# Second attention of a four-layer chain: where its two layer-norm roots are worked out, which bank holds its bias row, and when the exponential's table is asked for

## What was changed

- The aggregation of each group of four tiles moves into the int8 loop of VectorE, seven steps behind a tile's start; the loop's depth grows from 6 to 8.
- In the same loop GpSimd takes both roots of a group by a power operation of four columns: the first root in step t + 7 of the group's last tile t, behind that aggregation, the second in step t + 8 (five operations, each waiting for the one before). VectorE's two chains of Newton steps ahead of the second attention go.
- The second attention's bias row is made in bank 4 instead of bank 7, and TensorE no longer waits for the last tile of x before it.
- ScalarE issues one small exponential right behind the last Silu of the int8 loop.
- The counters of later roots are moved up by four (ROOTED), which alters no order.

```diff
--- before.py
+++ after.py
@@ -32,7 +32,7 @@
 LEAST = 3.0e38
 HIGH_BITS = 0xFFFFF000
 ATT_DEPTH = 8
-QFF_DEPTH = 6
+QFF_DEPTH = 8
 
 
 C_IDENT, C_HEAD, C_VALUE, C_SEQ, C_IOTA, C_ABOVE, C_ROW, C_SPILL, C_TILES, C_FIRST, C_END = 0, 128, 132, 260, 388, 428, 556, 572, 612, 684, 812
@@ -279,6 +279,7 @@
         p_turned, p_copied_act = sem("p_turned"), sem("p_copied_act")
         split_cleared = sem("split_cleared")
         roots_ready, k_spread = sem("roots_ready"), sem("k_spread")
+        twice_rooted = sem("twice_rooted")
         attended, sum_inverted, normed = sem("attended"), sem("sum_inverted"), sem("normed")
         o_turned, o_copied, y_done = sem("o_turned"), sem("o_copied"), sem("y_done")
         x_done = sem("x_done")
@@ -389,6 +390,7 @@
 
                 self.p_y, self.p_qk, self.p_v = (ps[:, 5, 256:384], ps[:, 6, 256:512], p_v) if self.multi else (ps[:, 2, 0:P], ps[:, 3, 0:256], p_v)
                 self.p_oT = ps[:, 1, 0:P]
+                self.p_row = ps[:, 4 if L == 1 else 7, 0:P]
                 self.y_at = (5, 7, 6, 6)[L]
         ATT = [Att(L) for L in range(4)]
 
@@ -448,28 +450,19 @@
                 qff_scales(dve)
                 dve.wait_ge(ctx_all_loaded, 16)
             else:
-                if A.L == 1:
-                    dve.wait_ge(q_stats, TILES)
-                    norm_roots(dve, 0)
-                elif A.L == 2:
+                if A.L == 2:
                     dve.wait_ge(moe_stats, 4)
                     norm_roots(dve, 0, done=(roots_ready, 1))
-                else:
+                elif A.L == 3:
                     norm_roots(dve, 0, done=(roots_ready, 2), tiles=range(HALF))
             dve.wait_ge(row_done, A.L + 1)
-            dve.tensor_scalar(bias_row[:, :], ps[:, 7, 0:P], gates[:, A.L:A.L + 1], None, ALU.mult).then_inc(row_copied, 1)
+            dve.tensor_scalar(bias_row[:, :], A.p_row, gates[:, A.L:A.L + 1], None, ALU.mult).then_inc(row_copied, 1)
             dve.wait_ge(row_copied, A.L + 1)
             if A.multi:
                 heads_vector(dve, A)
                 return
             if A.L == 1:
-
                 dve.wait_ge(ctx_rooted, 2)
-                second = moments[:, 2, :, 1]
-                linked_ln(dve, dve.tensor_tensor(second, moments[:, 0, :, 1], rstd[:, 0, :], ALU.mult))
-                linked_ln(dve, dve.tensor_tensor(second, second, rstd[:, 0, :], ALU.mult))
-                norm_roots(dve, 2)
-                linked_ln(dve, dve.tensor_tensor(rstd[:, 2, :], rstd[:, 2, :], rstd[:, 0, :], ALU.mult))
 
             def body(at):
                 if A.L == 1 and (i := at(A.y_at)) is not None:
@@ -481,6 +474,8 @@
                         norm_tile(dve, A.sub, i)
                     else:
                         r = i.par
+                        if i.t % 4 == 0:
+                            dve.wait_ge(twice_rooted, 5 * (i.t // 4 + 1))
                         dve.tensor_scalar(xnn[:, r, :], x[:, i.t, :], moments[:, 0, i.t, 0:1], rstd[:, 2, bass.ds(i.t, 1)],
                                           ALU.subtract, ALU.mult)
                         dve.tensor_scalar(ctx_norm[:, r, 0:CTX], ctx_all[:, i.t, :], moments[:, 1, i.t, 0:1],
@@ -849,16 +844,21 @@
             tile_steps(pe, body, ATT_DEPTH)
 
         def att_row_tensor(pe, A, wo):
-            x_ready(pe, A.sub)
+            if A.L == 1:
+                pe.wait_ge(xq_copied, 4)
+            else:
+                x_ready(pe, A.sub)
             if A.L == 0:
 
-                pe.matmul(ps[:, 7, 0:P], ones[0:1, :], att_row[0:1, 0, 0, :], start=True, stop=True).then_inc(row_done, 1)
+                pe.matmul(A.p_row, ones[0:1, :], att_row[0:1, 0, 0, :], start=True, stop=True).then_inc(row_done, 1)
                 qff_sum_tensor(pe)
             else:
 
                 if A.L != 2:
-                    pe.matmul(ps[:, 7, 0:P], value_bias[:, A.L, :], wo, start=True, stop=False)
-                pe.matmul(ps[:, 7, 0:P], ones[0:1, :], att_row[0:1, A.L, 1, :], start=A.L == 2, stop=True).then_inc(row_done, 1)
+                    pe.matmul(A.p_row, value_bias[:, A.L, :], wo, start=True, stop=False)
+                pe.matmul(A.p_row, ones[0:1, :], att_row[0:1, A.L, 1, :], start=A.L == 2, stop=True).then_inc(row_done, 1)
+            if A.L == 1:
+                x_ready(pe, A.sub)
             pe.wait_ge(row_copied, A.L + 1)
 
 
@@ -996,6 +996,9 @@
                 if (i := at(6)) is not None:
                     dve.wait_ge(x_done, 16 + i.t + 1)
                     dve.bn_stats(stats[:, 0, i.t, :], x[:, i.t, :]).then_inc(q_stats, 1)
+                if (i := at(7)) is not None and i.t % 4 == 3:
+                    dve.wait_ge(q_stats, i.t + 1)
+                    aggregate(dve, i.t // 4)
                 if (i := at(1)) is not None:
                     r = i.par
                     dve.wait_ge(hs_top, i.t + 1)
@@ -1009,6 +1012,22 @@
                     last_quads(i.t)
             tile_steps(dve, body, QFF_DEPTH)
 
+        def second_roots(pool, q):
+
+            some = slice(4 * q, 4 * q + 4)
+            root, var, both = rstd[:, 0, some], moments[:, 2, some, 1], rstd[:, 2, some]
+            link = [5 * q]
+
+            def linked(ins):
+                link[0] += 1
+                ins.then_inc(twice_rooted, 1)
+                pool.wait_ge(twice_rooted, link[0])
+            linked(pool.tensor_tensor(var, moments[:, 0, some, 1], root, ALU.mult))
+            linked(pool.tensor_tensor(var, var, root, ALU.mult))
+            linked(pool.tensor_scalar(var, var, EPS, None, ALU.add))
+            linked(pool.tensor_tensor(both, var, minus_half[:, :], ALU.pow))
+            pool.tensor_tensor(both, both, root, ALU.mult).then_inc(twice_rooted, 1)
+
         def qff_pool(pool):
 
             def body(at):
@@ -1017,6 +1036,10 @@
                     pool.wait_ge(hq_scaled, i.t + 1)
                     free_again(pool, hq_turned, 0, i, 2)
                     pool.tensor_tensor(hq[:, r, :], hq_t[:, r, :], round_col[:, 0:1].broadcast_to([P, INNER]), ALU.subtract).then_inc(hq_ready, 1)
+                if (i := at(7)) is not None and i.t % 4 == 3:
+                    quad_roots(pool, i.t // 4, ROOTED["second"] + i.t // 4 + 1)
+                if (i := at(8)) is not None and i.t % 4 == 3:
+                    second_roots(pool, i.t // 4)
             tile_steps(pool, body, QFF_DEPTH)
 
         def qff_copy_rows(act, g):
@@ -1059,6 +1082,8 @@
                         act.wait_ge(q_gu_ready, i.t // 4)
                     free_again(act, hid_ready, 0, i, 2)
                     act.activation(sil[:, r, :], ps[:, Q_G[r], :], ACT.Silu, scale=q_gu[:, i.t, 0:1]).then_inc(silu_done, 1)
+                    if i.t == TILES - 1:
+                        act.activation(early[:, :], ones[:, 0:1], ACT.Exp)
                 if (i := at(3)) is not None:
                     act.wait_ge(hq_turned, i.t + 1)
                     free_again(act, q_down, 0, i, 2)
@@ -1452,7 +1477,7 @@
             return linked
 
 
-        ROOTED = dict(first=0, int8=0, second=4, moe=4, third=4, late=6, fourth=8)
+        ROOTED = dict(first=0, int8=0, second=4, moe=8, third=8, late=10, fourth=12)
 
         class Blocks:
```

## The program it belongs to

```python
x = x + tanh(g_ffn[0]) * L0_ffn(layernorm(x))            # gate, up, down: rounded activations and weights
# second attention
x1 = layernorm(layernorm(x), ln1_g, ln1_b)               # both roots: rsqrt(var + EPS), twice
x2 = layernorm(ctx, ln2_g, ln2_b)
q, k, v = x1 @ Wq + bq, x2 @ Wk + bk, x2 @ Wv + bv
attn = softmax(q @ k.T * scaling)
x = x + tanh(g_xattn[1]) * ((attn @ v) @ Wo + bo)
```

## The kernel as it stood

| what | value |
|---|---|
| time, median of 3 runs | 743.96 us (742.63 to 745.58) |
| the profiled execution's own time | 743.05 us, span 741.2 us |
| busy over the span: TensorE / VectorE / ScalarE / GpSimd | 79% / 71% / 53% / 41% |
| the chain that ended last: TensorE / VectorE / issue / GpSimd | 60% / 18% / 7% / 6% |
| 95 to 105 us (int8 loop): VectorE / ScalarE / GpSimd busy | 9.69 / 7.76 / 5.10 us of 10 |
| 110 to 117 us (between the loops): VectorE / TensorE busy | 6.02 / 0.92 us of 7 |
| granted TensorE clock, 95 to 105 / 110 to 117 / 125 to 135 us | 0.88 / 0.50 / 1.00 of full speed |

### One profiled run, no edit

How to read it: one execution, slowest core, us unless ns; L and a number is a source line. 1 busy time by engine, 2 the same in 40 slices (tenths; PEclk the granted TensorE clock), 3 DMA queues, 4 the chain that set the end, 5 groups by cost and what they waited for, 6 DMA issues and landing times.

```text
span 741.2 us, 18707 instructions
## 1 busy us (share of the span) xinstructions
PE 584.1 (79%) x5772; PEld 486.9 (66%) x5775; DVE 527.9 (71%) x2055; ACT 389.5 (53%) x996; POOL 306.9 (41%) x367
## 2 busy tenths in 40 slices
PE   0885755967999999599985476996999858899980
PEld 0763434856799999467664376994666646899980
DVE  4797986879877777658888563785698875456671
ACT  0566865954344444266662164773666523767650
POOL 4857350000000000245651667666766436754442
PEclk9996576986999999769998577997899975999995
DMA  6116006000000000000000133543200022222423
GB/s 178 24 43 273 40 6 183 2 9 7 8 22 21 21 14 7 1 2 3 3 3 10 53 80 94 144 137 126 69 3 3 2 82 64 69 85 65 123 63 99
DMA packets 48112, 41.52 MB, mean 56 GB/s; under 512 B 12414, under 2 KB 42652, under 8 KB 47772
## 3 DMA queue, kind: packets, MB, share of 16 engines
q1 hardware_dynamic: 43420, 30.79, 14.5%
q0 software_dynamic: 4608, 9.68, 3.7%
HBM read 24.19 MB, written 16.24 MB: 55 GB/s over the span
## 4 chain that ended last, share of the span: by engine, by line
PE 60%; DVE 18%; issue 7%; POOL 6%; ACT 4%; DMA 3%; SPq 2%; POOLq 0%; DVEq 0%; ACTq 0%
PE ps L1842 11%; PE ps L1250 8%; PE ps L1852 5%; PE ps L777 4%; POOL expert_rows L1922 3%; PE ps L787 2%; PE ps L800 2%; PE ps L1269 2%; PE ps L1267 2%; PE ps L1268 2%; PE ps L825 2%; PE ps L793 2%; PE ps L830 1%; PE ps L1823 1%; PE ps L764 1%
## 5 line engine op out<-in xcount | busy, mean ns | idle before, releaser
L637 POOL TENSOR_SCALAR xn<-x,moments,rstd 128x128 f32<-128x128 f32 x32 | 25.4, 794 | 202.3 <-DVE rstd L628 200.7
L1842 PE MATMUL ps<-space,xT 128*128 128x128 f32 (+1 forms) x800 | 106.8, 283 | 0.0
L1842 PEld LDWEIGHTS ps<-space,xT 128*128 128x128 f32 (+1 forms) x800 | 99.2, 195 | 0.0
L1407 DVE SCALAR_TENSOR_TENSOR x<-ps,ew,x 128x128 f32<-128x128 f32 x272 | 76.4, 343 | 28.2 <-PE ps L1250 25.1
L1922 POOL DMA_INDIRECT expert_rows<-sent,slot x64 | 62.1, 970 | 63.3 <-DVE slot L1643 45.0
L1689 DVE TENSOR_TENSOR space<-sg,ps 128x256 f32<-128x256 f32 x120 | 41.3, 372 | 53.4 <-PE ps L1852 46.3
L1935 POOL DMA_INDIRECT expert_results<-space,b_to x62 | 59.4, 957 | 42.7 <-DVE b_to L1684 28.6
L1250 PE MATMUL ps<-w_dn,space 128*128 128x128 f32 x544 | 73.0, 282 | 4.4 <-DVE space L1423 4.4
L1250 PEld LDWEIGHTS ps<-w_dn,space 128*128 128x128 f32 x544 | 69.0, 193 | 10.1 <-DVE space L1423 5.3
L1302 ACT ACTIVATE space<-ps 128x512 f32<-128x512 f32 x64 | 38.2, 597 | 58.2 <-PE ps L1269 57.8
L1772 ACT COPY xT<-w_block 128x512 f32 (+1 forms) x80 | 55.9, 698 | 15.7 <-issue 11.6
(11 more groups left out here) (319 smaller groups left out, 1497.5 us busy)
## 6 DMA issues: line engine op xcount, KB each, us to landing
expert_rows<-w_block SPq DMA_DIRECT2D x2, 2700.0 KB, 11.3
space<-expert_rows SPq DMA_DIRECT2D x80, 67.5 KB
x_split<-expert_results SPq DMA_DIRECT2D x16, 256.0 KB, 3.6
w_block<-in_L_ffn_w_dram SPq DMA_DIRECT2D x2, 1024.0 KB, 7.2
space<-in_L_ffn_w_dram SPq DMA_DIRECT2D x32, 64.0 KB, 1.8
space<-in_L_ffn_W_dram SPq DMA_DIRECT2D x32, 64.0 KB, 2.2
space<-in_L_ffn_W_dram SPq DMA_DIRECT2D x8, 176.0 KB, 2.4
w_block<-in_L_ffn_w_dram SPq DMA_DIRECT2D x2, 512.0 KB, 9.8
```

Source lines behind the costliest of these rows:

```text
L1407: last = dve.scalar_tensor_tensor(x[:, t, :], ps[:, BANK_Y[g % 2], P * j:P * j + P], ew[:, t, bass.ds(n.n, 1)], x[:, t, :], ALU.mult, ALU.add)
L1842: last = pe.matmul(ps[0:size, bank[s % 2], P * c:P * c + P], b_w[:, s % 2, W * k + off:W * k + off + size], b_xT[:, s % 2, :], start=True, ...
```

## Measured

New time over old: 0.9946, so faster.

The changed kernel took 739.5 us, median of 9 runs (738.0 to 742.8), against 743.26 us (741.64 to 746.26) before: a ratio of 0.9946, 95% interval 0.993 to 0.9963, that is 2.8 to 5.2 us less. The profiled execution has a span of 737.7 us, 3.5 less than before.

What follows compares the result with a forecast made beforehand. The prediction took VectorE alone to set the time between the two loops. It summed 6.0 us gone there, 1.3 for the table load and 3.8 added in the int8 loop to -3.5 us: 740.4 us, range 737.0 to 743.0.

Steps and rivals of the forecast that it cites:

- Work between the loops: Between int8 loop and second attention: 6.0 us gone, from aggregation 0.9, first roots 2.5, second roots 3.2, less 0.6.
- The bias row: Between the loops: its products end after the last aggregation, taking an estimated 0.6 us off the saving there.
- The table load: Ahead of the attention's first exponential: all 1.28 us goes, since behind the last Silu it falls into a ScalarE wait.
- The loop: Int8 loop: 3.8 us longer, 1.3 from group 0 and 2.5 from group 1; groups 2 and 3 find GpSimd free.
- The mechanism: Int8 loop: GpSimd waits in program order, roundings come 2.6 and nearly 4 us late, ScalarE's in-order copy passes it on.
- The sum: Whole kernel: -6.0 - 1.3 + 3.8 = -3.5 us, about 740.4 us.
- the loop would absorb the roots: Int8 loop: both groups' waits and roots absorbed, giving 737 us.
- pass them on in full: Int8 loop: both groups' waits and roots cost 9.6 us against 7.3 gained, about 746.3 us.

## Afterwards

### Why the prediction was right, and which of its steps were off

**The cause.** The kernel became faster because 6.2 us of work of VectorE between two loops went, and by only 2.6 us in that stage because GpSimd, which took that work, held the int8 loop up by 2.85 of the 4.3 us that the loop grew by. In program order it waited for statistics ahead of a rounding that it could have done (2.85 us idle), and then worked 3.5 us on roots with only one rounding between them (91.89 to 93.31 and 94.35 to 96.45 us for the first group). Counted from VectorE's ninth product in the loop to the last down product, the loop took 20.73 us before and 25.00 after. With the roots moved by one step, which cuts that wait to 0.31 us, it took 22.15, and the kernel 737.1 us instead of 739.5. With all roots behind the loop's last rounding it took 22.16; with the wait left in the loop and only the work moved out, also 22.16. Neither the wait nor the work alone costs anything to speak of; one behind the other they overrun the slack. What is left of the loop's growth with the roots one step later, 1.42 us (22.15 less 20.73), is the price of the parts that nothing then hides: 0.78 is the table load, as measured in the kernel before with the early exponential alone (21.51 us), and the rest, by difference and not by an experiment of its own, the aggregations that VectorE now makes within the loop.

**Work between the loops, forecast 6.0 us gone: 6.2 us.** From the last down product to the attention's first transpose it was 9.42 us before and 3.20 after. That VectorE's aggregation and both chains of Newton steps could be counted off the chain's rows held, since nothing else ran beside them there.

**The bias row, forecast on the path with an estimated 0.6 us behind the last aggregation.** It was off the path before, ready 2.6 us ahead of its use. With the roots gone it is on the path, as forecast: put back into its old bank, behind the last addition to x, it lengthened the stretch by 0.62 us. In the changed kernel VectorE stood idle 0.17 us for the row's products, less than the estimate. So the move of the row is worth that, but only together with the roots.

**The table load, forecast 1.28 us gone because it falls into a wait of ScalarE: about 1.0 us.** Without the early exponential the changed kernel's attention made its last addition 1.15 us later; 0.14 of that were there ahead of the roots already, and the loop was no shorter (25.03 us from the ninth product against 25.00), so the load is free in the changed kernel. The reason given, ScalarE's wait, holds too: put into the kernel before, where GpSimd doesn't keep ScalarE waiting, the same instruction delayed the loop's end by 0.77 us, stood on its chain of waits and left a gain of 0.46. The page ScalarE: Activation LUTs of the Trainium skill (What ACT_TABLE_LOAD costs) gives 1283 ns for the load and about 1380 ns of drain besides. The trace agrees on the load (1.28 us) and shows no drain: in the kernel before the exponential started 0.01 us behind it, and at most 1.15 us came back.

**The loop, forecast 3.8 us longer: 4.3 us.** The mechanism was as forecast (the wait, the in-order rounding, ScalarE's copy held ahead of the Silu): one rounding was to come about 2.6 us late and the next nearly 4, and they came 2.8 and 3.7 us late. The term was short, 1.3 us for the first group where 1.52 was measured and 2.5 for the second where it was 2.75. The forecast took TensorE's turns at the lengths of the kernel before, but in the changed kernel the first group's turn of one tile (L1153) took 0.61 us instead of 0.39, at a lower granted clock; that turn stands on the chain of waits, and the 0.22 us are as much as the first group's term was short by. For the second group, whose last turns take 0.61 us in both kernels, the missing 0.25 us stay open. Stretches of both kernels, before first (engines' busy time in the order TensorE, weight loads, VectorE, ScalarE, GpSimd, then granted clock, DMA share, GB/s):

```profile
95.00:98.00 3.00, 1.61 (x11) 0.63 (x12) 2.93 (x10) 2.66 (x5) 1.84 (x2) 1.00 0.00 0
98.00:100.00 2.00, 1.23 (x10) 0.56 (x10) 1.93 (x8) 1.66 (x4) 0.84 (x2) 1.00 0.00 0
```

```profile
95.00:98.00 3.00, 1.75 (x12) 0.80 (x10) 2.67 (x9) 1.88 (x3) 2.84 (x5) 0.50 0.00 0
98.00:100.00 2.00, 2.00 (x13) 1.09 (x11) 1.31 (x6) 1.80 (x4) 0.92 (x2) 0.50 0.00 0
```

The same stretch ran at 2.4 GHz (1.00) before and at 1.2 GHz (0.50) after; VectorE, which set the pace before with 1.93 us busy of 2, had 1.31. In the changed kernel the clock fell while TensorE stood idle for 2.45 us in front of a late rounding, but that this idle time made it fall is not shown: with the roots one step later it fell there too, after no more than 0.95 us of idle time at a stretch. That kernel also shows that the lower clock alone does not lengthen the loop:

```profile
94.00:95.00 1.00, 0.81 (x9) 0.50 (x7) 0.97 (x3) 0.99 (x2) 0.75 (x5) 0.50 0.00 0
```

Its fourteenth product followed its ninth by 11.26 us, 0.26 more than in the kernel before and no more than with the wait alone (11.27); one group's aggregation lies in either.

**Not in the forecast: the attention's own start.** From first transpose to last addition the attention took 43.60 us before with the table load on its chain and 42.92 after without it, 0.68 less and not 1.28. TensorE's clock rose later in it. Second before and after the rise, kernel before:

```profile
122.00:123.00 1.00, 1.00 (x5) 1.00 (x6) 0.46 (x2) 0.70 (x2) 0.00 (x0) 0.50 0.04 11
123.00:124.00 1.00, 0.97 (x9) 0.76 (x7) 0.62 (x3) 0.80 (x3) 0.00 (x0) 0.94 0.00 0
```

And the kernel after:

```profile
123.00:124.00 1.00, 1.00 (x6) 1.00 (x6) 0.32 (x2) 1.00 (x5) 0.00 (x0) 0.54 1.22 291
124.00:125.00 1.00, 1.00 (x11) 0.93 (x10) 0.94 (x6) 0.84 (x4) 0.00 (x0) 1.00 1.21 289
```

By the granted clock's share of these rows it rose at about 123.06 us before, 5.4 us behind the first transpose at 117.71, and at about 123.9 after, 8.1 us behind that at 115.78. In the four profiles without a load on the attention's chain and without GpSimd's roots in its way, the attention took longer the later the clock rose: 42.10 us (5.5 us behind the first transpose, bias row back), 42.38 (6.2, early exponential alone), 42.79 (7.7, roots one step later), 42.92 (8.1, changed kernel). So an estimated 0.8 us of what the change gave (42.92 less 42.10) was spent at 1.2 GHz in this execution. That the clock is the cause is not shown: the four kernels differ in more than it (in the two longest a normalisation of VectorE also took 0.56 to 0.59 us instead of 0.35, beside a fill on GpSimd), and no run held the clock.

**The sum.** In the profiled pair: between the loops 6.22 less, the loop 4.29 more, the attention 0.68 less, 2.61 together, where 3.5 was forecast. The median gain, 3.76 us (743.26 less 739.5), came out nearer to the forecast's 3.5 than the stage did, and that is luck: of the spans' difference of 3.5 us, 0.9 arose behind the second attention. What made those 0.9 us, where the diff changes nothing but counters, no run here shows. The two outcomes named beside the forecast were that the loop would absorb the roots (737 us) or pass them on in full (746 us); neither happened, but with the roots one step later the loop did absorb them, and the kernel took 737.1 us.

### What to carry to other kernels

Work that is moved to an idle engine brings its waits along: ask not only whether the engine has room per step (here 1.16 us of 2.2), but what stands behind the new wait in program order, and put the new work behind everything that is ready by then. Putting the roots one step later in the same loop gave back 2.85 of the 4.3 us that the change had lost. And when the work between two loops goes, look at what ran hidden beside it: the bias row, off the path before, then sets the start.

### What the runs showed of the hardware

**A fill on GpSimd stops VectorE's normalisation.** In the kernel with the roots behind the last rounding, GpSimd's fill of vz fell into the attention (timeline; VectorE first, then GpSimd):

```profile
122.48 2.50 DVE L479 TENSOR_SCALAR xnn<-x,moments,rstd 128x128 f32<-128x128 f32 x1
122.74 2.29 DVE L481 TENSOR_SCALAR ctx_norm<-ctx_all,moments,rstd 128x96 f32<-128x96 f32 x1
...
122.63 1.81 POOL L2066 MEMSET vz<- 128x2048 f32 x1
124.37 0.52 POOL L2067 MEMSET even_odd<- 128x512 f32 x1
```

Two operations of 0.35 and 0.33 us took 2.50 and 2.29 and ended just behind the second fill; from 124 to 125 us TensorE had nothing to do. In the kernel with the wait alone, where the fill began at 126.21 us, the same two took 2.12 and 1.92. The page SBUF — State Buffer of the Trainium skill (SBUF: two separate sides) says that GpSimd and certain operations of VectorE share a pair of ports, and that whichever starts first keeps it for its whole instruction. The trace agrees for the fills in that both normalisations ended only behind them, though the first is recorded 0.15 us ahead of the first fill. For the power operation it does not agree: in the changed kernel the same normalisation took 0.35 us at 114.94, within a power operation of 1.04 us from 114.86. No run moved the fill elsewhere in that kernel, so what it cost is not known.

**Where TensorE's clock rises behind an idle stretch varied.** In the eight profiles it rose between 5.2 and 8.1 us behind the attention's first transpose, up from 1.2 to 2.4 GHz. The page TensorE: Matmul & The Clock Gate of the Trainium skill (Part 1: The HAM clock gate) says that the point of the rise depends on when the work begins and differs from run to run; the trace agrees that it varies; these are eight kernels with one profile each, so how much of the spread comes from when the work begins is not shown.
